# Edge attention in a four-layer GNN: the weighting of one group's values moves from DVE to ACT

**Profiler page.** How to read it: one execution, slowest core, us unless ns; L and a number is a source line. 1 busy time by engine, 2 the same in 40 slices (tenths; PEclk the granted TensorE clock), 3 DMA queues, 4 the chain that set the end, 5 groups by cost and what they waited for, 6 DMA issues and landing times. The chain is left out here.

```text
span 7309.9 us, 97165 instructions
## 1 busy us (share of the span) xinstructions
PE 4427.5 (61%) x25691; PEld 3263.9 (45%) x25691; DVE 3629.8 (50%) x7669; ACT 2259.3 (31%) x7764; POOL 3118.2 (43%) x3162
## 2 busy tenths in 40 slices
PE   1599677777766035555555505784265777677764
PEld 1366455556545023443433305774123555555542
DVE  8221488888853432222212211111424998999975
ACT  0132366666642210000001201221012555555550
POOL 0330477777720157777750020001003666666640
PEclk9999788888888567667765557997566888888885
DMA  3333688888841233333350026772114777777762
GB/s 119 87 124 120 198 258 253 256 256 256 258 99 57 67 94 104 103 103 104 104 96 27 26 46 216 261 239 75 55 59 153 223 225 223 228 225 222 223 154 78
DMA packets 603761, 1110.04 MB, mean 152 GB/s; under 512 B 157032, under 2 KB 416238, under 8 KB 599843
## 3 DMA queue, kind: packets, MB, share of 16 engines
q0 software_dynamic: 204144, 617.42, 29.0%
q1 hardware_dynamic: 399216, 488.05, 20.8%
HBM read 983.67 MB, written 208.59 MB: 163 GB/s over the span
## 5 line engine op out<-in xcount | busy, mean ns | idle before, releaser
L714 POOL DMA_INDIRECT l3e_kv<-t_table,k_recs x912 | 988.1, 1083 | 486.5 <-issue 245.6
L1370 PE MATMUL l2e_pA<-l2e_row,l2e_oh 128*128 128x257 f32 x1824 | 683.1, 539 | 749.1 <-issue 484.1
L714 POOL DMA_INDIRECT l0e_kv<-t_table,k_recs x912 | 971.5, 1065 | 291.1 <-issue 259.9
L1324 POOL DMA_INDIRECT l2e_row<-t_table,l2e_idx x912 | 880.2, 965 | 278.5 <-issue 277.5
L1370 PEld LDWEIGHTS l2e_pA<-l2e_row,l2e_oh 128*128 128x128 f32 x1824 | 466.2, 268 | 965.6 <-issue 877.0
L991 ACT ACTIVATE l0e_vw<-l0e_kv,l0e_w 128x64 f32<-128x64 f32 x2736 | 679.8, 334 | 0.0
L991 ACT ACTIVATE l3e_vw<-l3e_kv,l3e_w 128x64 f32<-128x64 f32 x2736 | 679.6, 334 | 0.1
L900 PE MATMUL l3e_pQE<-l3e_qb,l3e_ohT 128*128 128x256 bf16 x2736 | 412.0, 311 | 391.3 <-issue 360.8
L1349 DVE SCALAR_TENSOR_TENSOR l2e_acc<-l2e_acc,k_itf,l2e_pA 128x257 f32<-128x257 f32 x228 | 109.9, 482 | 928.6 <-issue 867.8
L948 PE MATMUL l0e_pA<-l0e_vw,l0e_ohf 128*128 128x260 f32 x1824 | 544.3, 451 | 11.7 <-ACT l0e_vw L991 8.0
L900 PEld LDWEIGHTS l3e_pQE<-l3e_qb,l3e_ohT 128*128 128x128 bf16 x2736 | 290.8, 109 | 487.2 <-issue 412.3
(11 more groups left out here) (452 smaller groups left out, 7574.5 us busy)
## 6 DMA issues: line engine op xcount, KB each, us to landing
exp_w<-in_L_gnn_w SPq DMA_DIRECT2D x224, 512.0 KB
t_table<-l0n_tab SPq DMA_DIRECT2D x26, 2048.0 KB, 6.9
l0e_qb<-t_q SPq DMA_DIRECT2D x228, 192.0 KB, 5.9
l3e_qb<-t_q SPq DMA_DIRECT2D x228, 192.0 KB, 4.1
t_agg<-l0e_acc SPq DMA_DIRECT2D x228, 130.0 KB
t_agg<-l3e_acc SPq DMA_DIRECT2D x228, 130.0 KB
l0e_drow<-t_drow SPq DMA_DIRECT2D x57, 512.0 KB, 6.4
l3e_drow<-t_drow SPq DMA_DIRECT2D x57, 512.0 KB, 6.0
```

The costliest lines, as they stand in the source:

```text
L714: pool.indirect_dma_start(kv[:, n % SK, g, :], None, table[:, :], bass.IndirectOffsetOnAxis(ap=K["recs"][:, n, g, ridx:ridx + 1], axis=0)) ...
L1324: pool.indirect_dma_start(row[:, s, g, 0:D], None, table[:, :], bass.IndirectOffsetOnAxis(ap=idx[:, i, g:g + 1], axis=0)).then_inc(row_rea ...
L1370: last = pe.matmul(pA[s % 2][:, 0:W], oh[:, s, g, :], row[:, s, g, :], start=(g == 0), stop=(g == G - 1))
```

**Old kernel.**

| | value |
|---|---|
| time, median of 3 runs | 7292.57 us (7288.69 to 7297.51) |
| profiled execution | 7311.86 us, span 7309.9 us |
| busy over the span | PE 61%, DVE 50%, ACT 31%, POOL 43% |
| layer 0 attention, 900 to 2000 us: mean busy per 100 us | PE 74.20, DVE 83.59, ACT 64.95, POOL 77.73 |
| layer 3 attention, 6000 to 7000 us: mean busy per 100 us | PE 70.54, DVE 90.77, ACT 54.82, POOL 66.83 |
| granted TensorE clock in those stretches | 0.81 to 0.88 |

**Task.**

```python
rel = rel_w[edge_relations]
mod_k = K[src] + 0.2 * rel[:, None, :]
scores = jnp.einsum('ehd,ehd->eh', Q[dst], mod_k) / D ** 0.5
seg_max = jax.ops.segment_max(scores, dst, num_segments=N)
ex = jnp.exp(scores - seg_max[dst])
denom = jax.ops.segment_sum(ex, dst, num_segments=N)
w = ex / denom[dst]
agg = jax.ops.segment_sum(w[:, :, None] * V[src], dst, num_segments=N)
```

**Modification.** DVE's weighing of an item now only copies the weights into the 65th columns; its multiply of group 3 is gone. ACT weighs groups 0 to 3 of each item, 16 operations in place of 12. ACT signals `vwa_ready` after group 3 and DVE signals `vwd_ready` after the copy.

```diff
-AW = 3
@@ DVE
                 if n >= VS:
                     dve.wait_ge(a_ps, n - VS + 1)
-                dve.tensor_copy(vw[:, v, :, :, DK], w[:, m % 2, j, :, :])
-                dve.tensor_tensor(vw[:, v, AW:G, :, 0:DK], kv[:, n % SK, AW:G, D:2 * D].rearrange("p g (h d) -> p g h d", h=H),
-                                  w[:, m % 2, j, AW:G, :].unsqueeze(3).to_broadcast([P, G - AW, H, DK]), ALU.mult).then_inc(vwd_ready, 1)
+                dve.tensor_copy(vw[:, v, :, :, DK], w[:, m % 2, j, :, :]).then_inc(vwd_ready, 1)
@@ ACT
                 for g in range(g0, g1):
                     for h in range(H):
                         last = act.activation(vw[:, v, g, h, 0:DK], kv[:, n % SK, g, D + h * DK:D + (h + 1) * DK], ACT.Copy, scale=w[:, m % 2, j, g, h:h + 1])
-                if g1 == AW:
+                if g1 == G:
                     last.then_inc(vwa_ready, 1)
@@ ACT
                 if y >= 0:
-                    weigh(y, 1, AW)
+                    weigh(y, 1, G)
```

**Forecast.** The prediction took layer 0 as bound by GpSimd's gathers and layer 3 as paced by DVE. From 7292.6 us it subtracted 42 us (layer 3) and 7 us (layer 0), giving 7243.6 us; it forecast 7243 us, range 7210 to 7283.

**Outcome.** Change in run time: +0.32%.

The changed kernel takes 7318.03 us (median of 10 runs, 7310.27 to 7332.7) against 7294.72 us (median of 11 runs on the same chips, 7282.85 to 7311.6). The ratio is 1.0032, 95% interval 1.0021 to 1.0043: slower by 0.3%, where 0.7% faster was forecast. The profiled execution took 7317.37 us, its span is 7315.8 us.

A forecast was written before the change was run, and what follows sets the result against it.

The forecast's parts named there:

- What bounds the stages: Layer 0 bound by GpSimd's gathers, about 1263 us, gaining 7 us; layer 3 paced by DVE, 91% busy.
- What DVE frees: Layer 3: removing DVE's 0.41 us multiply frees 0.33 us an item, 75 us over 228 items.
- How much of the 75 us: Layer 3: 55 to 60%, 42 us, is kept; the rest becomes longer waiting behind the next queries' load.
- ACT can take its extra work: ACT absorbs about 1.0 us an item: 303.7 of 1000 us idle in layer 3, near 83% busy in layer 0.
- the strongest way to slower: Both stages: first item's sums 1.0 us later in 57 blocks, costing 114 us against 49 gained, about 7358 us.

**Why the prediction was wrong.**

The main cause of the measured outcome: in layer 3 most of the time that DVE gained came back as waiting for what one query load in each block of four items holds up, and the change made that load land 0.6 us later (5.60 in place of 5.00 us after DVE has made the block's relation one-hots), so each of 57 blocks grew from 26.12 to 26.38 us. The load is late to begin with because SyncE issues in program order and has a load of relation rows ahead of it, for which it waits until DVE has made those one-hots. With the row loads of a block issued behind that query load and the store of the same step, and nothing else altered, the same change made the kernel faster, 7173.8 to 7147.6 us.

- What bounds the stages: layer 0 was said to be bound by GpSimd's gathers, with 7 us to gain. It gained 3 us (1237.5 to 1234.2 us). Right. Layer 3 was said to be paced by DVE because DVE is 91% busy. This is the step that failed. With DVE's multiply taken out alone, and nothing given to ACT, the kernel took 7305.8 us against 7295.0, ratio 1.0014 (1.0002 to 1.0026). DVE was busy 908 of 1000 us before, but 58 of its other 92 us were waits for the relation product (40.7 us) and for a store (17.6 us), and both come late because the relation row load holds up what SyncE issues behind it. With the row loads issued last, and no work taken from DVE, the first wait fell to 0.6 us, the second was gone, and the kernel took 7173.8 us, 121 us less.
- What DVE frees: 0.33 us an item, 1.32 us a block. Right as a size. From the arrival of the relation product to the end of the block, DVE needed 16.77 us before (26.12 - 9.35) and 16.44 us after (26.38 - 9.94): of the two multiplies freed there one was kept and the other came back as a longer wait for the spread of the maxima (0.27 to 0.63 us). The two others lie between the one-hots and DVE's start on the relation product. They came back, together with the 0.6 us by which that start moved, as waits for the store and for the relation product (0.57 + 1.08 to 1.08 + 1.90 us, 1.33 us more).
- How much of the 75 us (228 items at 0.33 us) is kept: the prediction named the query load behind the row loads, which was right, and the wait for the relation product, and yet kept 42 us. Two errors stand in that term. One freed multiply of four was kept in the block, not more than half, which alone would have left 57 x 0.33 = 19 us. And the load was taken to land where it did before, a term put at nothing. It landed later, and the query products started 0.64 us later (5.49 to 6.13 us), 57 x 0.64 = 36 us. The difference, 17 us lost, is near the 15 us by which 57 blocks grew.
- ACT can take its extra work: it found the time (its idle time before widening was 303.7 us in 1000, and 209.2 us after), but the work was not free, as the prediction had it. With four more operations an item on ACT and nothing taken from DVE the kernel took 7340.9 us against 7295.0, ratio 1.0059 (1.0036 to 1.0082), with the query products 0.52 us later (6.01 in place of 5.49). ACT's late sums, which the prediction named as the strongest way to slower, are not what reached the end of the changed kernel: the tensor engine did wait 1.3 us a block for them (50.2 us over 37 times), but then idled 6 us until the load was there.
- Why the load lands later is not shown. Each half of the change delays the query products by itself: they start at 5.98 us with DVE's multiply gone, 6.01 us with ACT's extra work and 6.13 us with both, against 5.49 us. Each half also moves the gathers of GpSimd: in the 5 us after the one-hots three start per block in the kernel before (3.0 on average by the timelines), and four with either half or with both (4.0). The relation rows ahead of the query load take 5.5 us from issue to landing in place of 4.2. But the gathers moved no more bytes in those 5 us (0.68 MB in place of 0.75), and holding two gathers of the block back until the load had landed doesn't settle it. It made the changed kernel as fast as the kernel before with the same hold (7306.4 and 7307.2 us), and it left 0.4 to 0.5 gathers a block to start in those 5 us; yet the load then landed at 5.20 us in the kernel before (5.00 without the hold) and at 5.36 us in the changed one (5.60). The order in which gathers, relation rows and queries share the DMA engines in those few microseconds is open.
- Also open: the profiled executions differ by 6 us (span 7309.9 and 7315.8), the medians by 23 us. The 12 us of layer 3 less the 3 us of layer 0 are of the size of the profiled pair's difference. The profiled execution of the kernel before took 7311.9 us, 17 us more than the median, and that of the changed kernel 7317.4 us, at its median of 7318.0; so that the profiler adds time isn't shown, and block lengths taken from this pair may understate the loss.

**What to carry to other kernels.**

Ask of the waits of a nearly saturated engine whether they come once a block, for something issued late; if so, time freed ahead of that point is not gained, and fixing the order of that issue comes first (121 us here, against 26 us for the change once it was fixed). A load that stands in a queue behind an instruction that waits for the consumer's own work closes a loop, and everything on the loop counts. Idle time of an engine that takes on work is no proof of room, when that engine also frees buffers for transfers: here four more operations an item on ACT, which was busy 55% of the time in layer 3, cost 46 us.

**What the runs showed of the hardware.**

The tensor engine's clock fell to its lower level (granted 0.50, 1.2 GHz) for the first query products after its 6.6 us of idleness, and was at 1.00 (2.4 GHz) again for those that start at 6427.84; the twelve matmuls took 2.72 us at the one level and 1.47 us at the other. Two stretches of the kernel before (PE busy, PEld, DVE, ACT, POOL, granted clock, DMA share, GB/s):

```profile
6421.64:6424.30 2.66, 2.63 (x12) 1.61 (x12) 1.25 (x2) 0.00 (x0) 1.89 (x2) 0.50 0.98 315
6427.84:6429.30 1.46, 1.46 (x16) 1.14 (x14) 1.43 (x2) 1.31 (x5) 1.01 (x2) 1.00 0.46 179
```

The instruction with which GpSimd issues a gather takes 0.95 us, but one that starts in the last 0.35 us before the block's zero, while DVE ends the relation one-hots, took 1.65 us on average with DVE's multiply behind them and 1.05 us without (1.60 and 1.05 us in the two kernels with the hold). The gathers behind it come earlier by as much. One block of the kernel before, then one of the changed kernel, GpSimd alone:

```profile
6416.07 1.80 POOL L714 DMA_INDIRECT l3e_kv<-t_table,k_recs  x1 [0.30 <-issue]
6418.17 0.95 POOL L714 DMA_INDIRECT l3e_kv<-t_table,k_recs  x1 [0.30 <-issue]
```

```profile
6418.09 1.06 POOL L713 DMA_INDIRECT l3e_kv<-t_table,k_recs  x1 [0.30 <-issue]
6419.45 0.94 POOL L713 DMA_INDIRECT l3e_kv<-t_table,k_recs  x1 [0.30 <-issue]
```

So work taken from DVE sped up this gather of GpSimd. The plainest case of DVE holding up a gather is the bfloat16 one-hot comparison of 2.28 us. All 40 gathers between 5700 and 6900 us that start inside it end 0.81 to 0.83 us after it, in the kernel before as in the changed one, as if most of their 0.95 us began only then. One of them in the changed kernel (DVE ends at 6054.88, the gather at 6055.70):

```profile
6052.60 2.28 DVE L736 TENSOR_TENSOR l3e_oh<-k_iotab,k_dlb 128x2048 bf16<-128x2048 bf16 x1
6052.76 2.94 POOL L713 DMA_INDIRECT l3e_kv<-t_table,k_recs  x1 [0.30 <-issue]
```

The Trainium skill, page "SBUF — State Buffer", section "Who interferes with whom", says that DVE and GpSimd share a pair of ports, and that while DVE runs in a mode that uses both pairs, the one that issued first holds it for the whole instruction. That a gather waits out a whole DVE instruction agrees with the trace; which ports are held no run here shows. The same section infers that a tensor-tensor operation leaves the generation of a gather's descriptors alone; the comparison above is one, and for this form these 40 gathers decide against that.

The query load landed between 5.00 and 5.60 us after the one-hots in the four kernels compared above, with and without the hold, on DMA engines that were 98% busy in the first of the two stretches above. The Trainium skill, page "DMA: Bandwidth & Descriptors", section "Issuing engines are not separate DMA queues", says that transfers issued by any engine run on the same 16 DMA engines and interleave. The trace agrees: in that stretch q0, with GpSimd's gathers, took 68.4% and q1, with SyncE's transfers, 30.0% of the 16 engines' time (queue, kind: packets, MB, share of 16 engines).

```profile
q0 software_dynamic: 170, 0.57, 68.4%
q1 hardware_dynamic: 230, 0.27, 30.0%
```
